# Block 0 transposed into two banks per tile, block 1 mixed ahead of the first w_in, last tile rounded on VectorE, and a new order on every engine

**Trace summary.** One profiled execution on the slowest core, in us unless ns is written; L12 is line 12 of the kernel. 1 busy time (PEld: TensorE's weight loads), 2 busy tenths in 40 slices (PEclk: granted clock), 3 DMA queues, 4 the chain that ended last, 5 costly groups with the idle time before them and its releaser, 6 DMA issues.

```text
span 133.2 us, 2825 instructions
## 1 busy us (share of the span) xinstructions
PE 124.4 (93%) x964; PEld 119.2 (89%) x964; DVE 100.5 (75%) x233; ACT 73.1 (55%) x137; POOL 80.6 (61%) x95
## 2 busy tenths in 40 slices
PE   6888999999999999999999999999999999999830
PEld 6777999999899999999999999999999999899710
DVE  3166869999996999489498849884997767975573
ACT  1934496938248736376266807781667363813540
POOL 7879458892365494726585846586466855663070
PEclk9999999999999999999999999999999999999995
DMA  3608717201501101103004020000200020002004
GB/s 80 189 14 198 253 42 182 71 6 54 133 3 38 51 6 53 39 4 82 8 5 159 0 79 5 0 0 18 69 0 0 0 79 5 0 0 79 0 0 158
DMA packets 9265, 7.19 MB, mean 54 GB/s; under 512 B 3555, under 2 KB 8483, under 8 KB 9252
## 3 DMA queue, kind: packets, MB, share of 16 engines
q1 hardware_dynamic: 8688, 6.89, 17.8%
q10 hardware_dynamic: 436, 0.07, 0.3%
q0 software_dynamic: 128, 0.07, 0.2%
HBM read 4.93 MB, written 2.10 MB: 53 GB/s over the span
## 4 chain that ended last, share of the span: by engine, by line
PE 82%; DVE 7%; DMA 4%; POOL 3%; issue 1%; ACT 1%; DVEq 0%; POOLq 0%
PE ps_g L286 6%; PE ps_g L347 6%; PE ps_g L287 6%; PE ps_z L287 5%; PE ps_z L347 5%; PE ps_z L286 5%; PE ps_o L286 5%; PE ps_o L287 5%; PE ps_o L385 5%; PE ps_h L325 5%; PE ps_y L454 4%; PE ps_h L332 2%; DMA wcond<-in_wcond,widx 2%; PE ps_y L290 2%; PE ps_a L415 2%; PE ps_y L291 2%
## 5 line engine op out<-in xcount | busy, mean ns | idle before, releaser
L1289 POOL TENSOR_TENSOR o_lo<-o,o_hi 128x512 fp32r<-128x512 f32 x15 | 19.3, 1287 | 22.4 <-ACT o_hi L1066 22.4
L1285 POOL TENSOR_TENSOR gsilu<-gclip,gsig 128x512 f32<-128x512 f32 x16 | 20.7, 1293 | 8.9 <-ACT gsig L1056 8.8
L679 DVE TENSOR_SCALAR gclip<-ps_g 128x512 f32<-128x512 f32 x16 | 11.0, 688 | 10.7 <-PE ps_g L347 10.7
L286 PE MATMUL ps_g<-xnt_hi,win_hi 128*128 128x256 f32 x66 | 17.9, 294 | 0.0
L287 PE MATMUL ps_g<-xnt_hi,win_lo 128*128 128x256 f32 x66 | 17.1, 282 | 0.0
L286 PE MATMUL ps_z<-xnt_hi,win_hi 128*128 128x256 f32 x62 | 17.1, 297 | 0.0
L1056 ACT ACTIVATE gsig<-gclip 128x512 f32<-128x512 f32 x16 | 10.1, 632 | 12.0 <-DVE gclip L679 12.0
L287 PE MATMUL ps_z<-xnt_hi,win_lo 128*128 128x256 f32 x62 | 16.1, 282 | 0.0
L1066 ACT CAST o_hi<-o 128x512 fp32r<-128x512 f32 x15 | 9.3, 619 | 11.8 <-DVE o L703 11.8
L286 PE MATMUL ps_o<-wout_hi,o_hi 128*128 128x256 f32 x60 | 15.7, 292 | 0.0
L1307 POOL TENSOR_TENSOR f<-f,fbias 128x512 f16<-128x512 f32 x7 | 9.0, 1292 | 10.6 <-DVE f L774 10.6
(11 more groups left out here) (189 smaller groups left out, 355.1 us busy)
## 6 DMA issues: line engine op xcount, KB each, us to landing
xrow<-in_x SPq DMA_DIRECT2D x8, 256.0 KB, 2.8
out<-xrow SPq DMA_DIRECT2D x7, 256.0 KB, 2.2
win<-in_win SPq DMA_DIRECT2D x4, 256.0 KB, 4.3
wdiag<-in_wcond SPq DMA_DIRECT2D x48, 4.0 KB, 1.5
wout<-in_wout SPq DMA_DIRECT2D x1, 512.0 KB, 6.8
wc<-in_wc SPq DMA_DIRECT2D x1, 256.0 KB, 3.9
out<-xrow SPq DMA_DIRECT2D x2, 128.0 KB, 2.0
la<-in_la SPq DMA_DIRECT2D x1, 128.0 KB, 2.8
```

The lines of the kernel that those rows point to most:

```text
L286: mm(dst, stat[0], mov[0], start=start, stop=False, **kw)
L679: nc.vector.tensor_scalar(gclip[:, p], bank_g[p][:, :, :], 15.0, -15.0, ALU.min, ALU.max).then_inc(gclip_done[p], 1)
L1285: nc.gpsimd.tensor_tensor(gsilu[:, p], gclip[:, p], gsig[:, p], ALU.mult).then_inc(gsilu_done[p], 1)
L1289: nc.gpsimd.tensor_tensor(o_lo[:, p], o[:, p], o_hi[:, p].bitcast(F32), ALU.subtract).then_inc(olo_done[p], 1)
```

**Starting point.**

| what | value |
|---|---|
| median of 3 runs | 134.91 us (134.62 to 135.73) |
| the profiled execution | 134.99 us, its span 133.2 us |
| TensorE busy | 124.4 us (93%) |
| VectorE busy | 100.5 us (75%) |
| GpSimd busy | 80.6 us (61%) |
| ScalarE busy | 73.1 us (55%) |
| TensorE's granted clock | 0.989 of full speed, mean |
| the chain that ended last | TensorE 82%, VectorE 7%, DMA 4%, GpSimd 3% |

**Computes.**

```python
h  = einsum('bct,bcd->bdt', x, weights[conditions])        # one 32x32 matrix per sequence
xn = layernorm(h) * gamma + beta
z, gate = split(xn @ W_in.T)                               # 512 each
o  = z * sigmoid(clip(z)) * softmax(-dt) * silu(clip(gate))
x  = x + (o @ W_out.T + h)
y  = x @ W.T + scale * (x @ A[adapter].T) @ B[adapter].T   # rank 16
q, s = per_token_quant_int8(y)
x  = x + float16((q @ weight.T) * s * w_scale + bias)
```

**Change tried.** Block 0's normalised tiles are transposed twice, into two banks. ScalarE reads one bank and writes gamma * x + beta directly as the high part; VectorE applies the same in place in the other bank and subtracts the high part there. The add of epsilon for block 0 moves from GpSimd to ScalarE. GpSimd forms block 1's diagonal ahead of the low parts of W_in, block 1's rows are loaded earlier, and the mix of block 1 follows the transposes without filler matmuls. The last tile's q is rounded by VectorE into a buffer of its own. The calls of all engines are put into a new order, in which w_in runs further ahead of w_out, project and ffn.

```diff
 # SyncE
+            sp.wait_ge(gathered, 1)
+            sp.dma_start(xrow[:, 1], x_dram[1]).then_inc(in_x[1], 16)
             sp.wait_ge(zeroed, 1)
             sp.wait_ge(state_done, 1)
             conditioning(2, 0, 2)
-            sp.wait_ge(gathered, 1)
-            sp.dma_start(xrow[:, 1], x_dram[1]).then_inc(in_x[1], 16)
+            sp.wait_ge(gathered, 2)
             sp.dma_start(win[:, 1, 0], t_in["win"][:, 1, 0]).then_inc(in_win[1][0], 16)
             sp.dma_start(win[:, 1, 1], t_in["win"][:, 1, 1]).then_inc(in_win[1][1], 16)
...
 # TensorE, xn_transpose_first(t)
-                for k in range(KD):
-                    last = nc.tensor.transpose((bank_o, bank_z[1])[t][:, 0, k * P:(k + 1) * P],
-                                               xn[:, t, k * P:(k + 1) * P], ident[:, :])
-                last.then_inc(xnt0_ps, 1)
+                for part, ready in (((bank_o, bank_z[1])[t], xnt0_ps), ((bank_z[0], bank_g[1])[t], xnt0_copy)):
+                    for k in range(KD):
+                        last = nc.tensor.transpose(part[:, 0, k * P:(k + 1) * P], xn[:, t, k * P:(k + 1) * P],
+                                                   ident[:, :])
+                    last.then_inc(ready, 1)
...
 # TensorE, the order at the start
-                keep_warm(11)
+                keep_warm(13)
             mix_first(0)
             mix_first(1)
+            decay_transpose()
             keep_warm(4)
             xn_transpose_first(0)
-            keep_warm(2)
             xn_transpose_first(1)
-            decay_transpose()
             mix(1)
-            keep_warm(4)
             w_in_gate(0, 0)
             w_in_z(0, 0)
+            w_in_z(0, 1)
             xn_transpose(1)
             w_in_gate(0, 1)
-            w_in_z(0, 1)
             w_in_gate(1, 0)
             mix(2)
             w_in_z(1, 0)
+            w_in_gate(1, 1)
+            w_in_z(1, 1)
+            xn_transpose(2)
             w_out(0, 0)
-            w_in_z(1, 1)
             w_out(0, 1)
...
 # TensorE, the order at the end
             w_out(7, 0)
             lora_a(6)
+            project(6)
+            lora_b(6)
+            q_transpose(5)
+            w_out(7, 1)
             ffn(5)
-            w_out(7, 1)
-            project(6)
             x1_transpose(7, 0)
-            lora_b(6)
+            q_transpose(6)
             x1_transpose(7, 1)
             lora_a(7, 0)
+            ffn(6)
+            lora_a(7, 1)
             project(7, 0)
-            lora_a(7, 1)
             lora_b(7, 0)
-            q_transpose(6)
             project(7, 1)
             lora_b(7, 1)
-            ffn(6)
             q_transpose(7, 0)
+            ffn(7, 0)
             q_transpose(7, 1)
-            ffn(7, 0)
             ffn(7, 1)
...
 # VectorE, affine_second is replaced
+            def affine_first(t):
+                if t == 0:
+                    dve.wait_ge(in_gb, 16)
+                dve.wait_ge(xnt0_copy, t + 1)
                 for k in range(KD):
-                    part = bank_z[1][:, 0, k * P:(k + 1) * P]
+                    part = (bank_z[0], bank_g[1])[t][:, 0, k * P:(k + 1) * P]
                     last = nc.vector.tensor_scalar(part, part, gb[:, k:k + 1], gb[:, KD + k:KD + k + 1],
                                                    ALU.mult, ALU.add)
-                last.then_inc(xnt0_second, 1)
+                last.then_inc(xng0_done, 1)
...
 # VectorE, row_scale(b, n)
+                if n == TILES - 1:
+                    dve.wait_ge(yinv_done, b + 1 + n)
+                    nc.vector.tensor_scalar(qf_last[:, :], y_bank(b, u)[:, n, :], yinv[:, cut], ROUND,
+                                            ALU.mult, ALU.add).then_inc(qf_second, 1)
...
 # VectorE, the order behind block 0's normalise
-            affine_second()
+            affine_first(0)
             xn_low_first(0)
+            affine_first(1)
             xn_low_first(1)
-            decay_columns()
             head_stats(1)
-            x_plus_h_first(0)
+            win_low(1, 1)
+            gate_clip(0, 0)
             x_plus_h(1)
-            gate_clip(0, 0)
+            z_clip(0, 0)
             win_low(1, 0)
...
 # VectorE, the order at the end
             row_scale(7, 0)
             row_scale(7, 1)
-            rescale(6)
             rescale(7, 0)
+            finish_last(0)
             rescale(7, 1)
-            finish_last(0)
             finish_last(1)
...
 # ScalarE
+            def variance_first(t):
+                if t == 0:
+                    act.wait_ge(consts, 5)
+                act.wait_ge(mv0_done, t + 1)
+                nc.scalar.activation(vareps[:, t:t + 1], meanvar[:, t, 1:2], ACT.Identity,
+                                     bias=lneps[:, 0:1]).then_inc(ve0_done, 1)
 
             def xn_high_first(t):
                 if t == 0:
-                    act.wait_ge(xnt0_first, 1)
-                else:
-                    act.wait_ge(xnt0_second, 1)
+                    act.wait_ge(in_gb, 16)
+                act.wait_ge(xnt0_ps, t + 1)
                 rows = slice(t * P, (t + 1) * P)
-                nc.scalar.copy(xnt_hi[:, 0, :, rows], (bank_o, bank_z[1])[t][:, 0, :]
-                               .rearrange("p (k n) -> p k n", k=KD)).then_inc(xnhi0_done, 1)
+                for k in range(KD):
+                    last = nc.scalar.activation(
+                        xnt_hi[:, 0, k, rows], (bank_o, bank_z[1])[t][:, 0, k * P:(k + 1) * P], ACT.Identity,
+                        bias=gb[:, KD + k:KD + k + 1], scale=gb[:, k:k + 1])
+                last.then_inc(xnhi0_done, 1)
...
 # GpSimd, the order at the start
             inverse_std_first(0)
             inverse_std_first(1)
+            diagonal_second()
             win_low(0, 0)
-            diagonal_second()
             win_low(0, 1)
```

More of the change, by code:

```diff
@@ L79, in build @@
         warm = sb("warm", [P, P])
-        issued = sb("issued", [P, 1])
+        issued = sb("issued", [P, EARLY // TILES])
         tabtest = sb("tabtest", [P, 2])
@@ L131, in build @@
         qf = sb("qf", [P, TILES, D], F16)
+        qf_last = sb("qf_last", [P, D], F16)
         qt = sb("qt", [P, KD, N], BF16)
@@ L409, in x1_transpose @@
                 u = parts(b)[n]
-                if b == LAST and n == 0:
+                if n == 0 and b > 0:
                     pe.wait_ge(xam_done, b)
@@ L461, in q_transpose @@
                     pe.wait_ge(in_ident16, 16)
-                pe.wait_ge(qf_done, b + 1 + n)
+                if n == TILES - 1:
+                    pe.wait_ge(qf_second, 1)
+                else:
+                    pe.wait_ge(qf_done, b + 1)
                 for k in range(KD):
@@ L505, in _ @@
             w_in_z(1, 0)
+            w_in_gate(1, 1)
+            w_in_z(1, 1)
+            xn_transpose(2)
             w_out(0, 0)
-            w_in_z(1, 1)
             w_out(0, 1)
-            w_in_gate(1, 1)
+            w_in_gate(2, 0)
+            mix(3)
             x1_transpose(0)
-            xn_transpose(2)
+            w_in_z(2, 0)
+            w_in_gate(2, 1)
+            w_in_z(2, 1)
+            xn_transpose(3)
             w_out(1, 0)
+            w_out(1, 1)
             lora_a(0)
+            w_in_gate(3, 0)
@@ L514, in _ @@
+            mix(4)
             project(0)
+            x1_transpose(1)
+            w_in_gate(3, 1)
             lora_b(0)
-            mix(3)
-            w_in_gate(2, 0)
-            w_in_z(2, 0)
+            xn_transpose(4)
+            w_in_z(3, 1)
+            w_in_z(3, 0)
+            w_in_gate(4, 0)
+            mix(5)
             q_transpose(0)
-            w_out(1, 1)
-            w_in_gate(2, 1)
-            x1_transpose(1)
+            w_in_gate(4, 1)
             ffn(0)
-            xn_transpose(3)
@@ L525, in _ @@
-            w_in_z(2, 1)
             lora_a(1)
+            w_out(2, 0)
+            w_out(2, 1)
+            w_in_z(4, 0)
             project(1)
-            w_in_gate(3, 0)
+            w_in_z(4, 1)
+            x1_transpose(2)
+            xn_transpose(5)
             lora_b(1)
[L530 to L538, removed]
@@ L539, in _ @@
-            xn_transpose(4)
             w_out(3, 0)
             lora_a(2)
+            mix(6)
+            q_transpose(1)
+            w_in_gate(5, 0)
+            ffn(1)
+            w_out(3, 1)
             project(2)
-            w_in_gate(4, 0)
+            x1_transpose(3)
             lora_b(2)
[L545 to L548, removed]
+            w_in_z(5, 0)
+            w_in_gate(5, 1)
+            xn_transpose(6)
             q_transpose(2)
-            w_in_gate(4, 1)
@@ L551, in _ @@
-            x1_transpose(3)
+            w_in_z(5, 1)
+            lora_a(3)
             ffn(2)
-            xn_transpose(5)
             w_out(4, 0)
-            lora_a(3)
             project(3)
-            w_in_gate(5, 0)
+            mix(7)
             lora_b(3)
-            mix(6)
-            w_in_z(5, 0)
+            w_in_gate(6, 0)
             w_out(4, 1)
-            w_in_z(5, 1)
```

(362 more changed lines are left out.)

29 lines of the change are left out of this document (13 added, 16 removed).

**Predicted.** TensorE was taken as the bound between 14.3 and 125.6 us, so only the ends could gain: 134.9 - 0.9 (tail) - 0.3 (front) = 133.7 us, with 132.1 to 135.6 us 8 times in 10.

**Outcome.** The edit cost 1.8% of the run time.

The changed kernel takes 137.38 us (median of 4 runs, 136.37 to 138.3) against 134.94 us (134.62 to 135.73): a ratio of 1.0175, with a 95% interval of 1.0102 to 1.0247. It is slower by about 2.4 us; 133.7 us had been forecast, with a range up to 135.6.

What follows compares the result with a forecast made beforehand.

Steps and rivals of the forecast that it cites:

- The step that failed: Between 14.3 and 125.6 us: TensorE is the bound, busy 20.00 of every 20 us, so reordering saves nothing, only adds waits.
- strongest way to the other side: At 30 to 40 us VectorE falls behind, TensorE waits 2 to 3 us, time 136 us; slower by over 1%: 0.18.
- The sum: Whole kernel: 134.9 us less 0.9 net at the end and 0.3 at the start gives 133.7 us.
- The front: Before 14.3 us: first w_in at about 12.8, 1.5 us earlier, of which 0 to 0.5 us is kept.
- The tail: Behind lora_b's end: 1.6 us less, reduced by ffn(6), 0.45 us, and shorter filling, about 0.3; net 0.9 us.
- thinner filling: Between w_out(7, 1) and lora_a(7, 0): shorter filling costs about 0.3 us.
- tile 0's finish in tile 1's waits: Last tile, behind lora_b: moving this finish, a 0.42 us add and one ahead of it, contributes to the 1.6 us saved.
- VectorE's rounding: Last tile, behind lora_b: an estimated 0.4 us replaces ScalarE's round of 0.56, part of the 1.6 us saved.

**Why the prediction was wrong.**

**The main cause.** The change is slower by about 2.4 us because VectorE stands, in order, at a small load that the change makes late. The load of the adapter indices was put behind eight small transfers on SyncE and landed at about 31.0 us. The mask made from it comes, in VectorE's row, ahead of the low part of block 2's normalised rows, which the new order wants 5.4 us earlier than before, and TensorE waited 1.74 us for that low part. With the two small loads put back alone the kernel took 133.80 us instead of 137.38. With the loads left late and only the mask moved down VectorE's row it took 134.42 us.

**The step that failed** is the one that says a new order between 14.3 and 125.6 us "can save nothing, it can only add waits", and then puts no wait into the sum. The forecast named falling behind as its strongest way to the other side, at 136 us, and gave as the reason VectorE's load, with waits for clips and combines. The wait that came was another: VectorE was not over-full (busy 8.64 of the 10 us from 30 to 40, against 9.59 before), it was idle for 1.13 us, at a transfer. (The 125.6 us, called the last TensorE work, is the end of lora_b; TensorE ran the last ffn until 128.4 us. The sum does not hang on it.) That the load would be late for its consumer could be read from the diff with the trace of the kernel before: the load is moved behind a run of transfers that took 8.31 us to issue, from about 20.3 to about 30 us, while its consumer, which ran at 32.8 us, is moved up VectorE's row. The mask stood ahead of the same low part in the kernel before too, and did no harm there: the load was long in, the low part was done at 35.46 us, and TensorE used it at 37.28; in the new order TensorE wants it at 31.9 us.

**What the wait grew by.** Between the mask and the awaited low part stands one more call, the low part of the low-rank weights A, a subtraction with both operands in SBUF, the on-chip memory. In the changed kernel it took 1.51 us, with GpSimd's product already running since 31.37 us; with the early load it ran at 29.65 us, ahead of that product, and took 0.42 us. In the changed kernel it ended 0.3 us after the first of the two products would have, at the 1.29 us each takes. The Trainium skill, "SBUF — State Buffer", section "Who interferes with whom", says that a VectorE instruction with two SBUF inputs contends with a GpSimd one that reads SBUF, that this is an exclusive lock, and that issue order decides which of the two blocks. By that rule the trace agrees: 1.51 us where it came second, 0.42 us where GpSimd was idle.

**The front** was forecast as a first w_in 1.5 us earlier, of which 0 to 0.5 us would be kept. It came 2.14 us earlier, 12.21 instead of 14.35 us, and waits of 0.52 us for the last win transfer and 0.54 us for block 1's normalised rows followed, as described. The term looks sized a little low, by single traces: in the kernel with the loads put back, lora_b of the last tile ends 0.3 us earlier than before although ffn(6), 0.45 us, now stands ahead of it. Putting the front's order back as well gave 133.88 us, no difference, so the order of the calls there is worth nothing measurable. No run put the early diagonal or block 0's new stages back, so what they are worth by themselves is not shown.

**The tail** was forecast as 1.6 us shorter behind lora_b, less 0.45 for ffn(6) and 0.3 for thinner filling. The part behind lora_b shrank by 0.84 us, from 5.28 to 4.44: half the forecast. Part of the step that failed there is tile 0's finish in tile 1's waits: VectorE takes its calls in order, the finish stands ahead of tile 1's rescale, and that rescale began about 0.3 us later than its ffn allowed. VectorE's rounding took 0.48 us instead of the estimated 0.4. Where the rest of the missing 0.76 us lies is not shown, as the forecast did not split its 1.6 us. On the kernel before, the same end alone gave nothing in the time (135.38 us); from the start of block 6's lora_b to the last add its trace is 0.18 us shorter, with block 6's rescale, 0.87 us, in VectorE's row too. With ffn(6) and that rescale moved ahead as well the kernel took 134.69 us, but that same stretch was no shorter (10.50 us against 10.25, and 10.43 before), so moving them is not shown to help.

**The sum.** Without the late load the kernel takes 133.80 us, close to the forecast 133.7, but a front that gave more and a tail that gave less than forecast make up for each other in that. That nearness is luck. What put the time outside the range is the one wait that the sum did not have, with what it brought behind it.

**What stays open.** The wait in the trace is 1.74 us, and curing it gave 3.0 to 3.6 us. About 0.6 us of the difference is a win transfer that landed later in the traced run. The changed kernel's three other runs were 0.9 to 1.9 us longer than the traced one. A longer wait and a fallen clock would explain that: with the front's old order TensorE waited 2.99 us for the same load, its clock then fell to half for over 3 us, and the kernel took 138.69 us. The mean granted clock of those three runs fits it: 0.974 to 0.977, against 0.991 in the traced run, 0.975 to 0.979 with the front's old order, and 0.988 to 0.994 with the two loads put back. It does not prove it: the kernel before, too, has runs of 134.6 to 135.0 us with a mean of 0.977 to 0.980. Those three runs left no trace, so it is not shown for them.

**What to carry to other kernels.**

When a diff moves a load in a queue, follow the load to its first consumer, and then to what stands behind that consumer in the same engine's row: an in-order engine makes everything behind it as late as the load, even work that has nothing to do with it (here a low part for which TensorE waited 1.74 us). Small transfers are not free to pass; eight of 4 KB, each behind a register read of its address, took over 8 us of SyncE's time here. And moving work "into a wait" of an in-order engine pays only if what was waited for then comes after it ends.

**What the runs showed of the hardware.**

- One idle stretch of TensorE of 2.99 us was followed by a granted clock of 0.50 (1.2 GHz) from 35 to 38 us; one of 1.74 us, in the changed kernel, was not (1.00 throughout the stretch from 30 to 40 us). So the price of a wait is not its length alone.
- The mask's small tensor_scalar (128 by 64) took 0.32 us in the kernel with the early load, where GpSimd was idle, and 1.40 us in the kernel before, where it ran from 33.00 beside GpSimd's product from 33.06 us. In the changed kernel it began 0.11 us ahead of GpSimd's product (31.26 against 31.37 us) and took 0.32 us as well. So at this size a neighbour can set the time: a start 0.06 us ahead of it did not prevent that, one 0.11 us ahead did.
- The cast behind the third win transfer began at 13.37 us in the kernel with the early load and at 14.29 us in the changed one, which had issued that transfer 0.13 us earlier (9.74 against 9.87 us). So up to a microsecond at the front is not the order's doing.
